# Low-rank factors laid out on 128 rows with zeros, and six matmuls on the identity in the first full task

### What does this kernel compute?

```python
def layer(out):                              # 6 layers, d_model 128, 16 heads of 8
    q, k, v = (out @ W + b for W, b in ...)
    phi = lambda x: concat[exp(u - n), exp(-u - n)]   # u = x @ omega, n = 0.5 * sum(x * x)
    a = causal_linear_attention(phi(q), phi(k), v)    # masked chunks of 128 and a running state
    h1 = layer_norm(out + a @ Wo + bo) * g1 + be1
    return layer_norm(h1 + relu(h1 @ W1 + bf1) @ W2 + bf2) * g2 + be2

def _qlora_linear(x, q, scale, bias, la, lb):         # 6 of them; rank 32, D 128
    w = _dequant(q, scale)                            # (q / 7.5 - 1) * scale of its group of 16
    base = einsum('btd,od->bto', x, w) + bias
    return base + einsum('btr,or->bto', einsum('btd,rd->btr', x, la), lb)

# the feed-forward part: 3 blocks
y = _qlora_linear(h, first weights of the block)
y = gelu(_layernorm(y, gamma, beta), approximate=False)
h = _qlora_linear(y, second weights of the block) + h

x = x + _layernorm(attention stack(_layernorm(x)))    # x is (4, 1024, 128)
x = x + _layernorm(feed-forward part(_layernorm(x)))
```

### Which lines change?

The host lays the low-rank factors out on 128 rows. `lora_a` of weight w stands on rows 32 (w mod 3) to 32 (w mod 3) + 31 and the other rows are zero; the second factors of three weights stand side by side in 128 columns, the last 32 of them zero, so that turning them gives rows that belong to the same ranks. `by_rank(w)` then returns all 128 rows for three weights at once, the zeros of `lora_a` cancel those of the other two, and ScalarE copies the turned factors in one copy of 128 x 256. Besides, `keep_warm(3, WARM_LATER)` is called twice in iteration 0: before the first and before the second group of scores.

```diff
--- before.py
+++ after.py
@@ -259,9 +259,9 @@

         QI = sb("q_int", [128, NW, D], I32)
         QW = sb("q_weights", [128, NW, D])
-        QSB = sb("q_scales_lora_b", [128, NW * (8 + 32)])
-        LA = sb("lora_a", [32, NW, D])
-        LBT = sb("lora_b_by_rank", [32, QBLK, 2, D])
+        QSB = sb("q_scales_lora_b", [128, NW * 8 + 2 * D])
+        LA = sb("lora_a", [128, NW, D])
+        LBT = sb("lora_b_by_rank", [128, 2, D])

         WQK, WV, WO = WA[:, :, 0:2 * D], WA[:, :, 2 * D:3 * D], WA[:, :, 3 * D:4 * D]
         WF = WFD[:, :, 0, :]
@@ -269,7 +269,7 @@
         BV = LROWS[:, :, 0:CPT, :]
         BO, G1, BE1, BF2, G2, BE2 = (LROWS[:, :, ROWS.index(name), :] for name in ("bo", "g1", "be1", "bf2", "g2", "be2"))
         QSC = QSB[:, 0:NW * 8].rearrange("p (w g) -> p w g", w=NW)
-        LB = QSB[:, NW * 8:NW * (8 + 32)].rearrange("p (w r) -> p w r", w=NW)
+        LB = QSB[:, NW * 8:].rearrange("p (n r) -> p n r", n=2)
         HF = XN[:, :, :, :].rearrange("p (b q) s f -> p b q (s f)", q=OWN)
         RQ, NQ = KTK[:, 0], KTK[:, 1]
         GF = QS[:, 0]
@@ -309,12 +309,14 @@

             return P[:, TABLES_BANK, 0:NCOL]

-        def pair_of_rows(step, n=128):
-
-            return P[0:n, banks_of(step, O1)[0], 0:2 * D]
+        def pair_of_rows(step):
+
+            return P[:, banks_of(step, O1)[0], 0:2 * D]

         def by_rank(w):
-            return LBT[:, w % QBLK, w // QBLK, :]
+
+
+            return LBT[:, w // QBLK, :]

         def q_half(what, p):

@@ -705,6 +707,7 @@
                         attend_state(it - 1)
                     if it == 0:
                         x_by_feature(it - 3)
+                        keep_warm(3, WARM_LATER)
                     if full_task(it):
                         scores(it, 0)
                     if feeds(it - 3) and it != 0:
@@ -722,6 +725,8 @@
                         first_product_low(it - 2, "W1a", (0, 1))
                     if any_task(it + 1):
                         values(it + 1)
+                    if it == 0:
+                        keep_warm(3, WARM_LATER)
                     if full_task(it):
                         scores(it, 1)
                     if full_task(it - 1):
@@ -753,8 +758,7 @@
                     claim(pe, "RANK", O1)
                     pe.wait_ge(q_in, 48)
                     for n in range(2):
-                        ins = nc.tensor.transpose(pair_of_rows("RANK", 32 * QBLK)[:, D * n:D * n + D],
-                                                  LB[:, QBLK * n:QBLK * n + QBLK, :].rearrange("p w r -> p (w r)"), IDN[:, :])
+                        ins = nc.tensor.transpose(pair_of_rows("RANK")[:, D * n:D * n + D], LB[:, n, :], IDN[:, :])
                     fill("RANK", O1, ins)

                 def lora_weights(k):
@@ -1140,11 +1144,8 @@
                     drain(step, O1, nc.scalar.activation(to.rearrange("p w d -> p (w d)"), pair_of_rows(step), ACT.Copy))

                 def lora_b_by_rank():
-
                     full(act, "RANK", O1)
-                    for w in range(QBLK):
-                        ins = nc.scalar.activation(LBT[:, w, :, :].rearrange("p w d -> p (w d)"),
-                                                   pair_of_rows("RANK", 32 * QBLK)[32 * w:32 * w + 32], ACT.Copy)
+                    ins = nc.scalar.activation(LBT[:, :, :].rearrange("p n d -> p (n d)"), pair_of_rows("RANK"), ACT.Copy)
                     drain("RANK", O1, ins)

                 def lora_weights(k):
@@ -1952,7 +1953,12 @@
     by_column = {"bf1": attn["bf1"].reshape(LAYERS * FT, D), "ln_g": ffn["ln_gamma"], "ln_b": ffn["ln_beta"],
                  "qb": ffn["biases"]}
     turned = {name: ffn[name].transpose(1, 0, 2).reshape(ffn[name].shape[1], -1) for name in
-              ("qweights", "scales", "lora_a", "lora_b")}
+              ("qweights", "scales")}
+
+    first, second = np.zeros((128, NW, D), np.float32), np.zeros((128, 2, D), np.float32)
+    for w in range(NW):
+        rank = slice(32 * (w % QBLK), 32 * (w % QBLK) + 32)
+        first[rank, w], second[:, w // QBLK, rank] = ffn["lora_a"][w], ffn["lora_b"][w]
     packed = {
         "w_attn": np.concatenate([attn[name] for name in ("Wq", "Wk", "Wv", "Wo")], 2),
         "w_ffn": np.stack([attn["W1"], attn["W2"].reshape(LAYERS, FT, 128, D).transpose(0, 2, 1, 3).reshape(LAYERS, 128, FF)], 2),
@@ -1960,8 +1966,8 @@
         "tables": np.concatenate([by_column[name] if name in by_column else attn[name] for name in COLUMNS]),
         "omega": attn["omega"].transpose(1, 0, 2),
         "q_int": turned["qweights"],
-        "q_scales_b": np.concatenate([turned["scales"], turned["lora_b"]], 1),
-        "lora_a": turned["lora_a"],
+        "q_scales_b": np.concatenate([turned["scales"], second.reshape(128, -1)], 1),
+        "lora_a": first.reshape(128, -1),
         "q_bias": ffn["biases"].reshape(1, NW, D),
     }
     return {f"packed_{name}": np.ascontiguousarray(a) for name, a in packed.items()}
```

### What did one profiled run look like?

One profiled execution on the slowest core, in us unless ns is written; L12 is line 12 of the kernel. 1 busy time (PEld: TensorE's weight loads), 2 busy tenths in 40 slices (PEclk: granted clock), 3 DMA queues, 4 the chain that ended last, 5 costly groups with the idle time before them and its releaser, 6 DMA issues.

```text
span 341.9 us, 15237 instructions; the slowest of 8 cores (335.2 to 341.9 us)
## 1 busy us (share of the span) xinstructions
PE 325.1 (95%) x6397; PEld 272.4 (80%) x6397; DVE 245.0 (72%) x565; ACT 217.1 (63%) x465; POOL 155.0 (45%) x233
## 2 busy tenths in 40 slices
PE   7798999999999999999999999999999988899993
PEld 7576888888888888888888887888888676687773
DVE  5657678778778777877877886887875396747255
ACT  2545766876876876786687686687656857261240
POOL 3501546624735553663462573454554640253132
PEclk9969999999999999999999999999999999998599
DMA  6003200120200021001021001024100000000000
GB/s 189 33 5 92 66 5 2 33 65 3 66 4 7 29 63 57 12 4 35 2 66 63 5 3 35 2 66 138 48 4 2 3 2 4 2 0 3 0 3 31
DMA packets 4535, 10.67 MB, mean 31 GB/s; under 512 B 652, under 2 KB 2004, under 8 KB 4468
## 3 DMA queue, kind: packets, MB, share of 16 engines
q1 hardware_dynamic: 3936, 9.33, 8.8%
q10 hardware_dynamic: 532, 0.37, 0.4%
HBM read 9.44 MB, written 0.26 MB: 28 GB/s over the span
## 4 chain that ended last, share of the span: by engine, by line
PE 87%; ACT 4%; issue 4%; DVE 3%; POOL 2%; POOLq 0%; DVEq 0%; ACTq 0%
PE banks L667 12%; PE banks L489 11%; PE banks L518 11%; PE banks L589 7%; PE banks L604 7%; PE banks L647 6%; PE banks L597 6%; PE banks L538 4%; PE banks L566 3%; PE banks L622 3%; PE banks L654 3%; PE banks L613 3%; PE banks L554 2%; PE banks L473 2%; PE banks L571 2%
## 5 line engine op out<-in xcount | busy, mean ns | idle before, releaser
L1381 DVE TENSOR_TENSOR scores_masked<-banks,causal 128x1024 f32<-128x1024 f32 x88 | 103.8, 1219 | 22.7 <-PE banks L489 21.4
L1781 POOL TENSOR_TENSOR ln_rstd<-ln_var_eps,minus_half 128x2 f32<-128x2 f32 x22 | 15.5, 705 | 73.5 <-DVE ln_var_eps L1401 73.2
L518 PE MATMUL banks<-scores_masked,v_padded 128*32 128x128 f32 x1408 | 45.0, 274 | 0.8 <-DVE scores_masked L1381 0.4
L489 PE MATMUL banks<-phi_q_by_parity,phi_k 32*64 32x256 f32 (+1 forms) x1408 | 43.7, 338 | 2.0 <-DVE scores_masked L1381 0.9
L667 PE MATMUL banks<-w_ffn,ff_feat 128*128 128x128 f32 x352 | 43.8, 276 | 0.4 <-ACT ff_feat L1134 0.4
L1052 ACT ACTIVATE lines_squares<-banks,b_qk 128x256 f32<-128x256 f32 x92 | 36.2, 476 | 10.6 <-PE banks L571 10.6
L667 PEld LDWEIGHTS banks<-w_ffn,ff_feat 128*128 128x128 f32 x352 | 41.3, 191 | 1.3 <-issue 0.6
L518 PEld LDWEIGHTS banks<-scores_masked,v_padded 128*32 128x32 f32 x1408 | 38.3, 110 | 1.9 <-issue 1.8
L1134 ACT ACTIVATE ff_feat<-banks,tables_by_feature 128x256 f32<-128x256 f32 x88 | 36.7, 481 | 4.7 <-PE banks L654 3.2
L489 PEld LDWEIGHTS banks<-phi_q_by_parity,phi_k 32*64 32x64 f32 x1408 | 28.8, 132 | 13.4 <-issue 4.1
L1069 ACT ACTIVATE phi_q<-banks 128x512 f32<-128x512 f32 x22 | 13.2, 599 | 35.4 <-PE banks L589 35.4
(11 more groups left out here) (155 smaller groups left out, 738.2 us busy)
## 6 DMA issues: line engine op xcount, KB each, us to landing
w_ffn<-packed_w_ffn SPq DMA_DIRECT2D x6, 512.0 KB, 3.9
layer_rows<-packed_layer_rows SPq DMA_DIRECT2D x5, 512.0 KB, 3.8
w_attn<-packed_w_attn SPq DMA_DIRECT2D x5, 256.0 KB, 2.6
x_in_tok<-x SPq DMA_DIRECT2D x4, 128.0 KB, 4.6
q_int<-packed_q_int SPq DMA_DIRECT2D x1, 384.0 KB, 4.5
q_bias_rows<-packed_q_bias SPq DMA_DIRECT2D x1, 384.0 KB, 5.3
layer_rows<-packed_layer_rows SPq DMA_DIRECT2D x1, 320.0 KB, 5.9
out<-x_tok SPq DMA_DIRECT2D x2, 128.0 KB, 1.7
```

Source lines behind the costliest of these rows:

```text
L489: return nc.tensor.matmul(P[where, g, CH * at:CH * at + CH * (halves.stop - halves.start)], k, q.rearrange("p h a i -> p (h a i)"), start= ...
L518: ins = nc.tensor.matmul(attn_bank(f)[to:to + 32, CH * s:CH * s + CH], VP[:, buf, s, 8 * f + 2 * g + par, :], SM[:, f, g, 1 - s, :, par, : ...
L1381: nc.vector.tensor_tensor(SM[:, f, 2 * pair:2 * pair + 2].rearrange("p g s h a i -> p g s (h a i)"), by_chunk_, MASK[:, :, :, :, :].rearra ...
```

### How fast was the old version?

| | before |
|---|---|
| time, median of 3 executions | 344.89 us (341.93 to 345.24) |
| the profiled execution's own time | 343.64 us |
| its span, core 3, the slowest | 341.9 us |
| spans of cores 0 to 7 | 339.9, 337.6, 339.7, 341.9, 335.2, 337.2, 341.7, 336.6 us |
| mean granted clock of cores 0 to 7 | 0.988, 0.998, 0.987, 0.973, 0.996, 0.997, 0.993, 0.995 |
| TensorE matmul busy | 325.1 us (95% of the span) |
| VectorE, ScalarE, GpSimd busy | 245.0, 217.1, 155.0 us |
| load of the first factors, of scales and second factors | 96 KB in 5.1 us, 120 KB in 4.0 us |
| low-rank factors copied by rank, ScalarE | 3 copies, 1.14 us together |

### Did it help?

New time over old: 0.9875, so faster.

The kernel after takes 338.97 us, the median of 5 executions, against 344.89 us before: the ratio is 0.9875, with a 95% interval of 0.9834 to 0.9916. The change is 1.25% faster, about 4.3 us; the two medians lie further apart, 5.9 us. One execution of each kernel (377.75 and 382.85 us), and one of the kernel before beside the experiments (361.95 us), was disturbed and is left out of the ratios.

The account below looks back on a forecast made before the run. TensorE was taken to set the pace in both changed stretches. 341.7 - 3.0 + 1.7 us beyond the span gave 340.4 us, up to 341.6 by the earlier median; the forecast was 340.8 us, between 338.0 and 343.2.

Parts of the forecast that it names:

- A switch between products of 128 and 32 rows costs 0.19 us: Folded-weight preparation near the end: a pair behind a switch takes 0.41 or 0.42 us, the first pair 0.22; each loses 0.19.
- The 16 switches are worth 3.0 us on every core: Folded-weight preparation on TensorE's chain: no switch is left with every factor on 128 rows, 16 x 0.19 = 3.0 us.
- The larger loads of the factors land long before their use: Loads of the low-rank factors: the larger transfers land long before the factors are used; no time was given.
- The added matmuls cost at most 0.1 us: Beginning: six matmuls lie in waits of 0.86 and 0.68 us; three need about 0.8 us, costing at most 0.1 us.
- They give back about 2.5 us where the clock had been at half: Beginning, cores 0, 2 and 3: if the added matmuls hold the clock, these gain about 2.5 us more.
- The chip gains little more than the switches: Whole chip: core 6, 0.2 us ahead of the slowest, lacks the early stretch, so time falls little more than 3.0 us.
- Products packed more densely bring the clock down near the end: Strongest slower way: denser products halve the clock on more cores, with masked scores delayed; about 346 us; 0.05 for over 1% slower.
- The copies on ScalarE are off the path: Folded-weight preparation: two of ScalarE's three copies of the turned factors go, off the path; no gain was counted.

### Why was the prediction right?

The forecast was 340.8 us: 3.0 us gained from a low-rank preparation without switches of rows, and little more. The kernel took 338.97 us, within the range of the forecast. As a ratio to the kernel before, 340.8 us would be 0.988, and 0.9875 was measured.

The main cause of the gain: TensorE no longer switches between products of 128 and of 32 rows while it prepares the folded weights. With the factors on 128 rows alone the kernel took 340.19 us, a ratio of 0.9899 to the kernel before, and the last part of a core's span, from the turning of the second factors to the end, fell from 39.6 to 37.0 us; with the added matmuls alone the ratio was 0.9984, no measured difference; with both it is 0.9875. What the added matmuls give on top of the factors on 128 rows is within the noise of these ratios.

- A switch between products of 128 and 32 rows costs 0.19 us: right, in its size and in what it is tied to. With the same products of 32 rows but 8 switches in place of 16 the last part took 38.1 us, 1.5 us less, which is 8 x 0.19 us. The Trainium skill, page "TensorEngine Tiling (Array Packing)", section "Key Properties", says that changing the tiling mode drains TensorE. The trace agrees, with 0.41 us for a pair of records behind a change and 0.22 us for one without.
- The 16 switches are worth 3.0 us on every core: right for TensorE and too high for the span. TensorE itself gained 2.94 us on core 6, but 0.33 us of it became a new wait: its next product needs tokens that VectorE normalizes, and they are ready at 315.6 us. The last part fell by 2.6 us. The step that missed is the path: the sum had taken it to be TensorE's to the last product, and after the change it runs through the norms on VectorE.
- The larger loads of the factors land long before their use: right. On core 6 the first factors were asked for at 235.8 us, landed 7.6 us later and were first used at 308.8 us.
- The added matmuls cost at most 0.1 us: right. Where the clock had held already, the first part, from the first scores to the first product of keys and values, went from 8.13 to 8.22 us.
- They give back about 2.5 us where the clock had been at half: mis-sized. There the first part fell from about 9.7 to 8.2 us, 1.5 us. The forecast had set its 2.5 us beside the spans of whole cores, and those also differ by a middle part of 274 to 278 us in which the cores differ at full clock too.
- The chip gains little more than the switches, as core 6, nearly the slowest, had no half clock early: this left out that near the end, too, the clock falls to half on some cores. With that fall the last part took 43.8 us on core 3 in place of 39.6. In 12 of the 25 later executions of the kernel before that the ratios of the experiments use (10 of 18 on one chip, 2 of 7 on another) some core had a mean clock of 0.984 or less. No core had in the 14 executions of the two kernels with fewer or no switches and without the added matmuls, whose traces show the half clock in the first part but not near the end. So this loss was a common one. With the added matmuls alone the last part took 41.2 us on three cores and 43.8 us on one; with 8 switches or none it did so on no core of any profiled execution.
- Products packed more densely bring the clock down near the end: this was the way to a slower time, and the opposite happened. After the change all cores of the profiled execution held full clock from 300 to 325 us, and no core had a mean clock under 0.995 in the four executions that the ratio uses.
- The copies on ScalarE are off the path: right; with four copies instead of one the last part was still 37.0 us.

Part of the nearness of forecast and result is luck. Of the 4.3 us by which core 6 went from 341.7 to 337.4 us, 2.6 us are the last part; 0.9 us are an earlier start of the first scores (before, TensorE waited 1.97 us for the load of the first weights) and 0.7 us the middle part, and no run shows that these two come from the change.

### What carries over to other kernels?

Where small contractions are mixed with full ones on TensorE's path, count the changes of rows, not the products: grouping products of one kind won half of the price with no new data, and padding with zeros to 128 rows won all of it at no cost per product (a pair of records starts 0.22 us after the last, as an unswitched pair did before), for 320 KB more to load off the path. A fix that keeps the clock in one stretch shows in the time of a chip only when the slowest core does not lose its clock in another; compare the clock of all cores, stretch by stretch, before judging it. When work goes from the path of one engine, look for what that engine waits for next: here 0.3 us of 2.9 were given back at once.

### What did the runs show of the hardware?

The granted clock of TensorE can fall while its records show no gap. With the added matmuls alone, core 1 had 5.00 us of 5.00 busy from 305 to 310 us at full clock (1.00, 2.4 GHz), the same from 310 to 315 us, where the mean clock was 0.77, and the same from 315 to 320 us at 0.50 (1.2 GHz). Up to 317.2 us products of 32 and 128 rows alternate there, with the products of the bias rows between them. The Trainium skill, page "TensorE: Matmul & The Clock Gate", Part 1, lists half rate as the state after idling and full rate as that of a busy engine. The head, from the first scores to the first product of keys and values, agrees with it in part. All cores of the kernel before waited there for 0.86 and 0.68 us, and 3 of 8 then had the half clock, while the others with the same waits kept the full one; with the waits filled it was on none of the 32 cores of four profiled executions. Near the end the records alone do not show such idling. A drain at each switch would be time in which the array does no work inside records that count as busy; that fits the page and the runs with fewer switches, but it was argued from them and not measured by itself.

The busy time of weight loads marks the switches, not the cores that lose their clock. From 310 to 315 us it is 3.67 us on core 1 of the kernel with the added matmuls alone and 4.85 us on core 6 of the kernel after. But it is as low, 3.76 us, on core 1 of the kernel before, which has the switches at the same place and kept its clock. Core 6 of after, then core 1 of before:

```profile
310.00:315.00 5.00, 5.00 (x42) 4.85 (x41) 4.34 (x17) 1.00 (x4) 2.03 (x3) 1.00 0.00 0
...
310.00:315.00 5.00, 5.00 (x25) 3.76 (x25) 4.65 (x18) 0.66 (x2) 2.19 (x3) 1.00 0.00 0
```

Which core loses its clock near the end stays open, and so does how few switches are few enough; only 16, 8 and none were tried.
